# Three thirds of gate and up in six PSUM banks, with the down products between the 128-row and the 64-row passes

### Which function is being tuned?

```python
# layer 0: 16 experts, 2 chosen per token, and 2 shared experts; layer 1: 8 experts, 2 chosen
shared_out = mean over s of (silu(x @ shared_wg[s]) * (x @ shared_wu[s])) @ shared_wd[s]
ge = x @ wg[e]                 # 192 -> 768
ue = x @ wu[e]                 # 192 -> 768
ye = (silu(ge) * ue) @ wd[e]   # 768 -> 192
out = shared_out + sum over the two chosen e of combine[n, e] * ye[e, n]
```

### What was edited?

Gate and up of a block use banks 0 to 5, one pair of banks for each third. All 128-row passes of the three thirds come first, then the down products of the preceding block, then all 64-row pairs, each third's signal (`gu`) behind its pairs. Turned inputs have bank 6 alone and the down products bank 7 alone. The shared expert works likewise in batches of three chunks of 128, and its down products have two banks instead of four. The order of the other engines' instructions stays.

```diff
@@ -765,9 +765,9 @@
                 def count_choices():
 
                     pe.wait_ge(m["oh"], 1)
-                    nc.tensor.matmul(ps[:G, 4, 0:NT * E], cst[:G, C_UPPER:C_UPPER + G],
+                    nc.tensor.matmul(ps[:G, 6, 0:NT * E], cst[:G, C_UPPER:C_UPPER + G],
                                      oh[:, 2, :, 0:E], start=True, stop=True)
-                    nc.tensor.matmul(ps[:, 5, 0:NT * E], ones[:G, :], oh[:, 2, :, 0:E],
+                    nc.tensor.matmul(ps[:, 7, 0:NT * E], ones[:G, :], oh[:, 2, :, 0:E],
                                      start=True, stop=True).then_inc(m["cnt"], 1)
 
                 def shared_expert(e, extra=None):
@@ -775,26 +775,28 @@
                     pe.wait_ge(s_wd, 16 * (e + 1))
                     for gi, tiles in enumerate(GROUPS):
                         lo, w = tiles[0] * G, len(tiles) * G
-                        for q in range(HC):
-                            if n % (3 * HC) >= 2:
-                                pe.wait_ge(m["mul"], n - 1)
-                            outs = [ps[:, 2 * (n % 2) + u, 0:w] for u in range(2)]
-                            left = [m_[:, :, q * 128:(q + 1) * 128] for m_ in (wah[0], wal[0])]
-                            right = [x[:, :, lo:lo + w] for x in (xh, xl)]
-                            product_pair(outs, left, right, True)
-                            mm = product_halves(outs, left, right, True)
-                            mm.then_inc(m["gup"], 1)
-                            n += 1
-                            if extra and n == 2:
+                        right = [x[:, :, lo:lo + w] for x in (xh, xl)]
+                        for q in range(0, HC, 3):
+                            left = [[m_[:, :, (q + i) * 128:(q + i + 1) * 128] for m_ in (wah[0], wal[0])]
+                                    for i in range(3)]
+                            outs = [[ps[:, 2 * i + u, 0:w] for u in range(2)] for i in range(3)]
+                            for i in range(3):
+                                if (n + i) % (3 * HC) >= 3:
+                                    pe.wait_ge(m["mul"], n + i - 2)
+                                product_pair(outs[i], left[i], right, True)
+                            for i in range(3):
+                                product_halves(outs[i], left[i], right, True).then_inc(m["gup"], 1)
+                            n += 3
+                            if extra and n == 3:
                                 extra()
                         pe.wait_ge(m["mul"], n)
                         if extra and gi == 0:
                             pe.wait_ge(m["idx"], 1)
                         for j, t in enumerate(tiles):
-                            if ny % NT >= 4:
-                                pe.wait_ge(m["dne"], ny - 3)
+                            if ny % NT >= 2:
+                                pe.wait_ge(m["dne"], ny - 1)
                             for q in range(HC):
-                                mm = nc.tensor.matmul(ps[:G, 4 + ny % 4, 0:D], hsh[:, q, j * G:(j + 1) * G],
+                                mm = nc.tensor.matmul(ps[:G, 6 + ny % 2, 0:D], hsh[:, q, j * G:(j + 1) * G],
                                                       wd[:, 0, q, :], start=q == 0, stop=q == HC - 1)
                             mm.then_inc(m["dnp"], 1)
                             ny += 1
@@ -810,11 +812,11 @@
 
                 def turn_x(n, s, k):
                     pe.wait_ge(xg_in[l][s], 16 * (k + 1))
-                    wait_from(pe, b["te"], n - 1)
+                    wait_from(pe, b["te"], n)
                     for c in range(2):
                         for j in range(2):
                             o = c * BLOCK[l] + j * BT[l]
-                            mm = nc.tensor.transpose(ps[:, 4 + s, o:o + BT[l]],
+                            mm = nc.tensor.transpose(ps[:, 6, o:o + BT[l]],
                                                      xg[:BT[l], s, j, c * HALF:c * HALF + 128], ident[:BT[l], :BT[l]])
                     mm.then_inc(b["tp"], 1)
 
@@ -822,27 +824,29 @@
                     pe.wait_ge(b["wl"], PIECES * (n + 1))
                     pe.wait_ge(b["te"], n + 1)
                     right = [x[:, s, 0:2 * BLOCK[l]].rearrange("p (c t) -> p c t", c=2) for x in (xgh, xgl)]
+                    outs = [[[ps[:, 2 * third + u, i * BLOCK[l]:(i + 1) * BLOCK[l]] for u in range(2)] for i in range(2)]
+                            for third in range(3)]
+                    left = [[[w[:, :, (2 * third + i) * 128:(2 * third + i + 1) * 128] for w in (wah[s], wal[s])]
+                             for i in range(2)] for third in range(3)]
                     for third in range(3):
-                        pair = (s + third) % 2
-                        wait_from(pe, b["hm"], 3 * n + third - 1)
-                        outs = [[ps[:, 2 * pair + u, i * BLOCK[l]:(i + 1) * BLOCK[l]] for u in range(2)]
-                                for i in range(2)]
-                        left = [[w[:, :, (2 * third + i) * 128:(2 * third + i + 1) * 128] for w in (wah[s], wal[s])]
-                                for i in range(2)]
+                        wait_from(pe, b["hm"], 3 * n + third - 2)
                         for i in range(2):
-                            product_pair(outs[i], left[i], right, i == 0)
+                            product_pair(outs[third][i], left[third][i], right, i == 0)
+                    if not isinstance(n, int) or n >= 1:
+                        down_y(n - 1, 1 - s, k - 1 + s)
+                    for third in range(3):
                         for i in range(2):
-                            mm = product_halves(outs[i], left[i], right, i == 1)
+                            mm = product_halves(outs[third][i], left[third][i], right, i == 1)
                         mm.then_inc(b["gu"], 1)
 
                 def down_y(n, s, k):
                     pe.wait_ge(wd_in[l][s], 16 * (k + 1))
                     pe.wait_ge(b["hm"], 3 * (n + 1))
-                    wait_from(pe, b["ye"], n - 1)
+                    wait_from(pe, b["ye"], n)
                     for j in range(2):
                         for q in range(HC):
                             o = q * BLOCK[l] + j * BT[l]
-                            mm = nc.tensor.matmul(ps[:BT[l], 6 + s, j * D:(j + 1) * D], hb[:, s, o:o + BT[l]],
+                            mm = nc.tensor.matmul(ps[:BT[l], 7, j * D:(j + 1) * D], hb[:, s, o:o + BT[l]],
                                                   wd[:, s, q, :], start=q == 0, stop=q == HC - 1)
                     mm.then_inc(b["dn"], 1)
 
@@ -850,8 +854,6 @@
                     if more:
                         turn_x(n + 1, 1 - s, k + s)
                     gate_up(n, s, k)
-                    if not isinstance(n, int) or n >= 1:
-                        down_y(n - 1, 1 - s, k - 1 + s)
                 turn_x(0, 0, 0)
                 over_blocks(pairs, step)(pe)
                 down_y(2 * pairs[1] - 1, 1, pairs[1] - 1)
@@ -1012,7 +1014,7 @@
                             act.wait_ge(m["gup"], n + 1)
                             if n % (3 * HC) >= 2:
                                 act.wait_ge(m["mul"], n - 1)
-                            nc.scalar.activation(silu[:, n % 2, 0:w], ps[:, 2 * (n % 2), 0:w], ACT.Silu, scale=XW
+                            nc.scalar.activation(silu[:, n % 2, 0:w], ps[:, 2 * (n % 3), 0:w], ACT.Silu, scale=XW
                                                  ).then_inc(m["silu"], 1)
                             n += 1
                 if l == 0:
@@ -1031,20 +1033,20 @@
                 def take_x(n, s):
                     act.wait_ge(b["tp"], n + 1)
                     free(n)
-                    nc.scalar.mul(xgh[:, s, 0:2 * BLOCK[l]], ps[:, 4 + s, 0:2 * BLOCK[l]], X_SCALE
+                    nc.scalar.mul(xgh[:, s, 0:2 * BLOCK[l]], ps[:, 6, 0:2 * BLOCK[l]], X_SCALE
                                   ).then_inc(b["teh"], 1)
 
                 def swish(n, s, third):
                     pair = (s + third) % 2
                     act.wait_ge(b["gu"], 3 * n + third + 1)
                     wait_from(act, b["hm"], 3 * n + third - 1)
-                    nc.scalar.activation(silu[:, pair, 0:2 * BLOCK[l]], ps[:, 2 * pair, 0:2 * BLOCK[l]], ACT.Silu, scale=XW
+                    nc.scalar.activation(silu[:, pair, 0:2 * BLOCK[l]], ps[:, 2 * third, 0:2 * BLOCK[l]], ACT.Silu, scale=XW
                                          ).then_inc(b["sl"], 1)
 
                 def take_y(n, s, k):
                     act.wait_ge(b["dn"], n + 1)
                     wait_from(act, y_out[l][s], 16 * k)
-                    nc.scalar.copy(ysb[:BT[l], s, :, :].rearrange("p j n -> p (j n)"), ps[:BT[l], 6 + s, 0:2 * D]
+                    nc.scalar.copy(ysb[:BT[l], s, :, :].rearrange("p j n -> p (j n)"), ps[:BT[l], 7, 0:2 * D]
                                    ).then_inc(b["ye"], 1)
 
                 def step(n, s, k, more):
@@ -1353,7 +1355,7 @@
 
```

(12 more changed lines are left out.)

### Where does the old version spend its time?

One profiled execution on the slowest core, in us unless ns is written; L12 is line 12 of the kernel. 1 busy time (PEld: TensorE's weight loads), 2 busy tenths in 40 slices (PEclk: granted clock), 3 DMA queues, 4 the chain that ended last, 5 costly groups with the idle time before them and its releaser, 6 DMA issues.

```text
span 996.8 us, 20616 instructions
## 1 busy us (share of the span) xinstructions
PE 767.8 (77%) x7632; PEld 631.6 (63%) x7632; DVE 531.4 (53%) x1148; ACT 337.1 (34%) x664; POOL 156.6 (16%) x140
## 2 busy tenths in 40 slices
PE   4872577788779599999987689999985039999930
PEld 1672466666545488898954468888864028888830
DVE  2537667776552756446324466666655325545412
ACT  1221344444301255445311144444332125554400
POOL 2337000000038600000062000000000530000034
PEclk9986678877599799999999789999985559999975
DMA  6762000000222278777520000000000357878622
GB/s 160 212 224 63 1 2 0 0 0 1 96 75 57 70 216 228 216 220 220 162 61 23 1 1 1 0 0 0 0 1 0 91 145 229 239 228 231 179 66 71
DMA packets 43125, 94.45 MB, mean 95 GB/s; under 512 B 7940, under 2 KB 20372, under 8 KB 42955
## 3 DMA queue, kind: packets, MB, share of 16 engines
q1 hardware_dynamic: 37322, 80.88, 28.8%
q0 software_dynamic: 5760, 13.02, 4.2%
HBM read 80.98 MB, written 12.88 MB: 94 GB/s over the span
## 4 chain that ended last, share of the span: by engine, by line
PE 53%; DVE 21%; issue 8%; DMA 6%; ACT 5%; POOL 4%; SPq 1%; DVEq 0%; ACTq 0%; POOLq 0%
PE ps L845 13%; PE ps L577 8%; PE ps L323 7%; PE ps L332 7%; PE ps L326 6%; PE ps L797 4%; DMA big<-w 3%; DVE mx L1241 2%; DVE work L1248 2%; POOL slots L522 2%; DVE big L1195 2%; POOL big L533 2%; DMA shared<-xcol 2%; PE ps L560 2%; DVE work L1253 2%
## 5 line engine op out<-in xcount | busy, mean ns | idle before, releaser
L845 PE MATMUL ps<-wd,hb 128*96 128x192 f32 (+1 forms) x768 | 131.8, 329 | 0.0
L845 PEld LDWEIGHTS ps<-wd,hb 128*96 128x96 f32 (+1 forms) x768 | 117.5, 156 | 8.8 <-issue 2.4
L1155 DVE SCALAR_TENSOR_TENSOR shared<-wraw,shared 128x768 f16<-128x768 f32 x99 | 105.6, 1069 | 26.7 <-ACT shared L910 24.8
L522 POOL DMA_INDIRECT slots<-xn,slot_i x44 | 43.4, 987 | 455.7 <-DVE slot_i L1403 442.9
L533 POOL DMA_INDIRECT big<-slots,slot_i x44 | 44.0, 1000 | 325.6 <-SPq L454 312.8
L910 ACT ACTIVATE shared<-wraw 128x768 f16<-128x768 f32 x99 | 82.6, 836 | 20.8 <-DMA wraw<-e_wa 20.2
L1479 DVE SCALAR_TENSOR_TENSOR xgl<-ps,xgh 128x384 f16<-128x384 f32 (+1 forms) x32 | 16.8, 524 | 128.6 <-ACT xgh L1034 128.5
L323 PE MATMUL ps<-xgh,shared 128*128 128x192 f16 (+1 forms) x384 | 78.0, 246 | 1.4 <-DVE xgl L1479 1.2
L326 PE MATMUL ps<-xgh,shared 128*128 128x192 f16 (+1 forms) x384 | 77.3, 244 | 0.0
L577 PE MATMUL ps<-xh,ah 128*128 (+1 forms) x396 | 65.0, 219 | 5.0 <-ACT work L941 2.9
L947 ACT ACTIVATE work<-work 108x432 f32<-108x432 f32 (+1 forms) x55 | 34.9, 635 | 92.6 <-DVE work L1248 92.4
(11 more groups left out here) (199 smaller groups left out, 2048.5 us busy)
## 6 DMA issues: line engine op xcount, KB each, us to landing
wraw<-e_wa SPq DMA_DIRECT2D x64, 288.0 KB, 3.4
wd<-e_wd SPq DMA_DIRECT2D x32, 576.0 KB, 4.2
wraw<-e_wa SPq DMA_DIRECT2D x64, 192.0 KB, 3.8
wraw<-e_wa SPq DMA_DIRECT2D x64, 96.0 KB, 3.3
shared<-xcol SPq DMA_DIRECT2D x11, 408.4 KB
slots<-zero POOLq DMA_DIRECT2D x7, 576.0 KB, 4.3
big<-w SPq DMA_DIRECT2D x4, 907.5 KB
work<-a_w SPq DMA_DIRECT2D x1, 2304.0 KB, 8.7
```

Source lines behind the costliest of these rows:

```text
L522: nc.gpsimd.indirect_dma_start(out=slots_dram, out_offset=bass.IndirectOffsetOnAxis(ap=slot_i[:rows, k, t:t + 1], axis=0), in_=xn[:rows, t ...
L845: mm = nc.tensor.matmul(ps[:BT[l], 6 + s, j * D:(j + 1) * D], hb[:, s, o:o + BT[l]], wd[:, s, q, :], start=q == 0, stop=q == HC - 1)
L1155: nc.vector.scalar_tensor_tensor(out=wal[s][:, p, :], in0=wraw[:, p, :], scalar=W_SCALE, in1=wah[s][:, p, :], op0=ALU.mult, op1=ALU.subtra ...
```

### What were the times without the change?

| | |
|---|---|
| median of 3 runs | 999.2 us |
| profiled execution | 998.67 us, span 996.8 us |
| PE busy | 767.8 us, 77% |
| PEld busy | 631.6 us, 63% |
| DVE busy | 531.4 us, 53% |
| ACT busy | 337.1 us, 34% |
| POOL busy | 156.6 us, 16% |
| chain that ended last | PE 53%, DVE 21%, issue 8%, DMA 6%, ACT 5%, POOL 4% |

### What happened to the run time?

Run time went up by 8.6%.

The changed kernel takes 1086.8 us (median of 4, 1080.67 to 1089.12) against 999.87 us (median of 4 runs of the kernel before): a ratio of 1.086, 95% interval 1.0817 to 1.0903. The profiled execution took 1080.67 us, with a span of 1078.8 us against 996.8.

What follows compares the result with a forecast made beforehand. TensorE was taken as the bound in the routed blocks. The sum was 999 before, plus 65 for seams, plus 4 for last down products, less 2 for the shared expert: 1066 us, range 1042 to 1100.

Steps and rivals of the forecast that it cites:

- The chain at the seam: Between routed blocks: from first 64-row pair through swish, multiply and late weight splits 4.45 us; period 11.55 us.
- The number of seams: Routed blocks: 16 in each of two layers, hence 30 seams, each 2.15 us longer: 65 us.
- The last down products: End of each layer's routed blocks: the last down product loses its cover, two times 1.8 us.
- The switches: TensorE in routed blocks: a switch costs 0.10 us; six per block become two, 0.4 us less per block.
- The shared expert: Shared expert: four fewer switches per batch and later multiplies about cancel; minus 2 us in the sum.
- The clock: Routed blocks: granted clock might fall as in the attention stages, 20 to 80 us more, outside the sum.
- The share of idle time: Routed blocks: the gaps make TensorE idle a quarter of each block.
- The transfers: Routed blocks: transfers have more time per block and should not bind; no size given.
- The other side: Splits run ahead of thirds: 32 blocks save 0.4 us each, shared expert 4 us: 982 us; faster 3%.

### Why was the prediction right, and which term it undersized?

The main cause: the change ends each third of gate and up only in the last 1.6 us of a block, behind the down products. ScalarE and VectorE split the next block's weights in an order fixed by the program, pieces 1 and 2 after those thirds, and nothing on TensorE covers that any more. TensorE, without a wait in the routed blocks of layer 0 before, waited 58.6 us in all for the split. When all splits were issued ahead of the thirds, with every other part of the change kept, the kernel took 986.17 us instead of 1086.8; with the splits left late and the down products alone put back behind the pairs, it took 990.16 us.

- *The chain at the seam.* The prediction had 4.45 us from the first 64-row pair to the next block's first product, put together from the distances of the kernel before; 4.47 us was measured, and a period of 11.45 us against 11.55 forecast. The rows held because no engine changed its order and no length changed, only the start of the chain.
- *The number of seams.* A seam is the passage from one block to the next; 30 seams at 2.15 us were forecast, 65 us. The trace has 57.7 us in 28 steps, 2.06 us each. About as forecast.
- *The last down products.* They lose their cover, which was put at 1.8 us in each layer. TensorE waited 3.25 us ahead of them in layer 0, where two splits stand between the multiplies, and 1.49 us in layer 1, where none do; before, it didn't wait there. That is 4.7 us together against 3.6: the sum is near, the equal shares were wrong.
- *The switches.* A switch between 128-row passes and 64-row pairs was priced at 0.10 us and four fewer per block at 0.4 us. With the splits first, the period in layer 0 is 8.97 us on average against 9.39: 0.42 us; with the down products put back behind the pairs it is 8.97 us as well, and both kernels have two switches per block. The Trainium skill says in TensorEngine Tiling (Array Packing), of the array's tiling modes, that changing the mode, not just the tile, drains the engine. The traces agree that a change takes time: 0.18 us between starts at a change, 0.083 without one. That the array drains there is not seen in them.
- *The shared expert.* Forecast as about 2 us gained, since the later multiplies and the fewer switches were to cancel nearly. The second of the two shared experts alone took 57.7 us instead of 63.3, 5.6 us less, more than both were given. The first lost 4.8 us at its end, where its last down products wait for one of now two banks (8.64 us instead of 3.86 from VectorE's last split there to the first block). Together about 1 us gained: the forecast came near by luck, through two larger effects that it didn't have.
- *The clock.* This is the term that was mis-sized. The prediction left it out of the sum, as a possible 20 to 80 us on the upper side, and pointed to the attention stages, where the strip of the granted clock shows 6 to 8 tenths. It did come, at the low end: in 14 of 28 steps from block to block the granted clock fell from 1.00 to 0.50 just after the gap, for about 3.3 us, and each spell cost 1.65 us, 23.1 us in the trace. 32 products of 108 rows, put into the gap ahead of each block with their result thrown away, brought the clock back to 1.00 in the blocks and the kernel to 1072.4 us. The profiled executions differ by 82.0 us: 57.7 for the seams, 23.1 for the clock, 4.0 for the last step of each layer, less 2.8 for the rest. The forecast was 65, nothing, 4 and less 2, so its 1066 us is too low by the clock and a little too high by the seams. Since the gap was counted on, a part of that cost belonged in the likeliest case. The share of idle time was itself put too high: TensorE was idle in 19% of the steps of layer 0 and 21% of layer 1, not in a quarter, since the four transposes of the next inputs run in the gap and the low clock makes the busy part longer.
- *The transfers.* They were said to have more time and not to bind. That held for the changed kernel: the waits for the next rows (0.8 us in layer 0, 9.4 in layer 1) fall in the gap that the split sets. When the 128-row passes waited for two of the three weight pieces only, which shortened the gap and took 1043.36 us, they came out as the next limit, 15.3 us in 150 in layer 0.
- *The other side.* 982 us was given for the case that the splits run ahead of the thirds. In the changed kernel they don't, but the kernel that was given that order took 986.17 us.

On the clock the Trainium skill says, in TensorE: Matmul & The Clock Gate, section What's actually happening: "the default state is throttled, and activity releases the throttle." The traces agree in the main: the clock was 0.50 after waits and came back to 1.00 amid work, and extra products in the gap kept it there. But not every wait cost a spell. The section HAM oscillation — how this bites in real kernels, on the same page of the Trainium skill, describes a kernel in which each wait for a transfer costs such a spell again. Here it is a like pattern with a wait for another engine, but only in ten of 14 steps of layer 0 and four of 14 in layer 1, and the products after the wait ran at 1.00 for 0.5 us before the clock fell.

### What carries over to other kernels?

When work is moved to a later place in one engine's order, look at what the other engines have queued behind its result: here two weight splits that didn't need the result stood behind it in program order, and moving them ahead turned a loss of 8.6% into a gain of 1.3%. Ask of every long stretch on the busiest engine what it hides: behind the pairs, 4 us of down products cover two late splits and a multiply that end 2.75 us after the last pair (428.83 to 431.58), and a gain of 0.4 us per block in switches couldn't pay for losing that. And price an idle gap on TensorE above its own length: a block that was longer by 2.06 us through the gap lost a further 0.8 us to the low clock on average (23.1 us over 28 steps).

### What did the hardware show that was not expected?

The same gap doesn't always lower the clock. The idle time before 431.78 was 2.34 us and the clock stayed at 1.00. At the next seam the idle time was as long, 0.40 us ahead of the transposes and 1.87 us before 443.23, and it was followed by a spell at 0.50, which began 0.5 us after the products had started again and lasted about 3.3 us. The steps of layer 0 ran long, long, short nearly throughout; those of layer 1, 0.7 us shorter at the same clock, were long about one time in three or four. What a spell cost was the same in both, 1.65 us. Which gap is followed by a spell and which is not stays open.

Work whose result is thrown away made the kernel faster: 32 products per block, 1.95 us each time, 1086.8 to 1072.4 us. They were not free everywhere: in the first block, at low clock, they took 3.62 us, and in all the kernel regained 14.4 us where the spells had cost about 23.
